# Attention super-slots of 32 instead of 16 units, with context banks shared with the projections and both output halves behind all twelve projections

## The chip, the cores and the metric

The kernel runs on one core of a Trainium2 chip. A core has five engines that work side by side, each through its own instructions in order: TensorE (PE in the views; PEld is its weight load), VectorE (DVE), ScalarE (ACT), GpSimd (POOL) and SyncE (SP), whose queue issues the DMA transfers. They wait for one another by semaphores. The metric is the device time of one execution in microseconds.

## The reference

64 samples of 64 tokens with 256 features pass through a small attention block (called z below) and then two cross-attention layers and an MLP. The change touches the two layers:

```python
h = layer_norm(x) * scale + offset                       # 256 features
q = h @ wq + bq;  k = ctx @ wk + bk;  v = ctx @ wv + bv  # 16 heads of 128
k = concat([k, bias_k]);  v = concat([v, bias_v])        # one more key: 65
w = softmax(q @ k.T / sqrt(128))
x = x + concat_heads(w @ v) @ wo + bo
...
x = x + gelu(layer_norm(x) @ w_fc1 + b_fc1) @ w_fc2 + b_fc2
```

All is float32. A product of two matrices of full width is done as three matmuls of parts, hi x hi, hi x lo and lo x hi, where hi is the rounded operand (dtype fp32r) and lo the rest.

## The kernel before

Tokens go in 8 blocks of 512 (8 samples, in 4 pairs), each through layer 1, then each through layer 2: 16 blocks, each with 16 heads in 4 groups of 4. A *unit* is one sample and one head: 64 queries by 64 keys. The two samples of a pair lie in the two halves of the 128 partitions. The old kernel steps in *super-slots* U of two pairs and four heads, so 16 units; there are `STEPS` = 8 in a block and `LAST` = 128 in all. Each engine has its own program, a loop over U written by hand; nothing else sets the order.

TensorE in super-slot U: the first half of the logits (`logits(U, 0)`, L1243), the values of the slot before (`values(U - 1)`, L1259), the second half of the logits, six projections of six 512-column matmuls each (`project`, L1144; V and two Q, or two Q and four K, for the slots to come), and the output of the slot before (`output(U - 1)`, L1275, 24 matmuls of 256 columns). Logits and values run as 64x64 passes, four at a time in the four quarters of the array; each float32 matmul of this kind appears as two records. Once a block, `finish` (L1285) adds the bias key's value.

In eight slots, four at the start of each layer's life, a bias row `W` (L1190) is projected too; twice, parameters `R`.

PSUM has eight banks: two (`ps_pr`) take the projections by turns, two (`ps_l`) the logits, two (`ps_c`) the values, two (`ps_o`) the output. `bank_plan` writes down for each projection its bank and the use before, whose evacuation TensorE awaits.

VectorE (`super_slot` in its program) takes the logits' maximum (L974), subtracts it (L978), sums (L983) and normalises (L988, L989) what ScalarE has put through exp (L747), and transposes (L992, L993). SP then sends the probabilities in four transfers to where values read them. The context in PSUM is split by ScalarE (`cx_hi`, L735) and VectorE (`cx_lo`, L963); the latter stands behind the slot's own softmax. In the steps u = 2 and 3 of a block VectorE makes layer norm's statistics (L836, L840) and normalises (L846, L850) for the next block; GpSimd makes the inverse root between them (L534, L536). ScalarE and GpSimd split the weights of the next layer into hi (L638) and lo (L552) in the slots that the table `SPLITS` names, and the context block into `c_hi` (L644) and `c_lo` (L562) once a block. GpSimd also writes the bias key as a 65th column beside the keys (L543).

The MLP's first product for block 0 (`F`, tiles 0 to 7) is projected in the last two slots, its tiles 0 to 3 put by and taken through gelu later. The second product is L1321.

Of the kernel before, what the change touches and what calls it, by code (L numbers as in the profile page):

```python
# [15 lines left out]
F32 = mybir.dt.float32  # L16
# [43 lines left out]

RAW = 4
FIRST_TILES = (0, 1, 4, 5, 2, 3, 6, 7)
BIAS_ROWS = {0: 0, 1: 1, 2: 2, 4: 3, 61: 4, 63: 5, 65: 6, 67: 7}
PARAMETERS = {59: 1, 123: 2}

def projections(U):
    n, ph = U // 2, U % 2
    at = HG * n + HG
    if U < LAST - 2:
        uses = ([("V", HG * n + p) for p in range(PAIRS)] + [("Q", at), ("Q", at + 1)] if ph == 0
                else [("Q", at + 2), ("Q", at + 3)] + [("K", at + h) for h in range(HG)])
    elif U == LAST - 2:
        uses = [("V", HG * n + p) for p in range(PAIRS)] + [("F", 0), ("F", 1)]
    else:  # L80
# [26 lines left out]
SPLITS = {0: [("v", 1), ("o", 0)], 1: [("k", 2)], 2: [("q", 3), ("v", 2), ("o", 1)], 3: [("k", 3), ("o", 2)], 4: [("v", 3)], 5: [("o", 3)],  # L107
# [3 lines left out]

# [32 lines left out]
def build(nc, x, ctx, ctx_t, zw, zb, weights, rows, bo, b2, out):  # L144
# [39 lines left out]
    pt_sb, _ = sp.put("pt_sb", [P, 2 * HG, Q])  # L184
    q_sb, shared_at = sp.put("q_sb", [P, 6, TOK])
# [4 lines left out]
    cx_hi, _ = sp.put("cx_hi", [P, 2, HG * P], F32R, cx_at)  # L190
    cx_lo, _ = sp.put("cx_lo", [P, 2, HG * P], F32R, cx_at + PART)
    sp.at = cx_at + 2 * PART
    k_sb, _ = sp.put("k_sb", [P, HG, 2 * PAIRS, KEYS])
    s_sb, _ = sp.put("s_sb", [P, 2 * HG, KEYS])
# [1185 lines left out]
```

## Time and profile before

| | us |
|---|---|
| median of three runs (2080.8 to 2087.56) | 2082.89 |
| the profiled execution | 2086.33 |
| its span, first to last instruction | 2084.7 |
| TensorE busy | 2046.9 (98%) |
| VectorE busy | 1111.9 (53%) |
| ScalarE busy | 1055.3 (51%) |
| GpSimd busy | 307.4 (15%) |

The profile is of one execution; its rows have a start, a duration, an engine, a line of the kernel, and out<-in by the program's names. Durations of matmuls overlap, since they are pipelined: the time between two starts tells their pace. A bracket at a row's end tells how long the engine had been idle and what released it.

### The profile page before, as it was taken

To read this page: it belongs to the slowest core of one execution; us is meant where nothing else is said; L and a number is where in the kernel's file an instruction comes from. 1 tells how busy PE (TensorE), PEld (TensorE's weight loads), DVE (VectorE), ACT (ScalarE), POOL (GpSimd) and SP (SyncE) were. 2 spreads that over 40 slices of the span, in tenths; PEclk is the share of its full clock that TensorE was granted. 3 is DMA by queue.
4 is the path that set the end of the run, shared out by engine and by line. 5 is a ranking of instruction groups with operands and counts; after the bars stand their busy time and mean duration, and the time that the engine had idled before them with its cause. 6 is when DMAs were issued, how large, how long until landed. Compare 5 with 4: busy or idle time off the path is not lost.

```text
span 2084.7 us, 61754 instructions
## 1 busy us (share of the span) xinstructions
PE 2046.9 (98%) x27403; PEld 1775.4 (85%) x27403; DVE 1111.9 (53%) x2134; ACT 1055.3 (51%) x1861; POOL 307.4 (15%) x275
## 2 busy tenths in 40 slices
PE   8988999999999999999999999999999999998999
PEld 5776888888888888888888888888888888887998
DVE  6895755454545454544555444444454545455564
ACT  6886454444444444445554444444444444444654
POOL 6882310000000000001320000000000000111121
PEclk9999999999999999999999999999999999999999
DMA  4532111111111111113421111111111111223432
GB/s 142 185 85 65 24 41 41 43 42 43 42 44 42 42 41 36 43 43 104 121 64 42 44 42 43 42 44 42 42 42 44 42 44 42 55 55 89 135 107 71
DMA packets 317683, 125.01 MB, mean 60 GB/s; under 512 B 253004, under 2 KB 302570, under 8 KB 317418
## 3 DMA queue, kind: packets, MB, share of 16 engines
q1 hardware_dynamic: 317418, 121.07, 22.3%
q8 instruction: 216, 3.54, 0.7%
q14 instruction: 49, 0.40, 0.1%
HBM read 73.83 MB, written 29.36 MB: 49 GB/s over the span
## 4 chain that ended last, share of the span: by engine, by line
PE 92%; DVE 3%; POOL 3%; issue 1%; ACT 1%; DMA 0%; SPq 0%; DVEq 0%; ACTq 0%; POOLq 0%
PE ps_pr L1144 55%; PE ps_o L1275 17%; PE ps_l L1243 7%; PE ps_c L1259 6%; PE ps_o L1321 4%; POOL z_xn L529 1%; PE ps_l L1101 1%; POOL z_sn L530 1%; DVE z_nmx L817 1%; PE ps_o L1136 1%; PE ps_pr L1091 1%; POOL z_rs L525 0%; DVE s_sb L989 0%; PE ps_o L1285 0%; DVE z_p L823 0%
## 5 line engine op out<-in xcount | busy, mean ns | idle before, releaser
L974 DVE TENSOR_REDUCE small<-ps_l 128x8 f32<-128x520 f32 x128 | 89.6, 700 | 593.4 <-PE ps_l L1243 593.4
L735 ACT ACTIVATE cx_hi<-ps_c 128x512 fp32r<-128x512 f32 x254 | 137.9, 595 | 404.7 <-PE ps_c L1259 404.7
L1275 PE MATMUL ps_o<-w_hi_o,cx_hi 128*128 128x256 f32 x1016 | 286.4, 282 | 4.8 <-DVE cx_lo L963 4.8
L1275 PE MATMUL ps_o<-w_lo_o,cx_hi 128*128 128x256 f32 x1016 | 285.5, 281 | 0.0
L1275 PE MATMUL ps_o<-w_hi_o,cx_lo 128*128 128x256 f32 x1016 | 285.0, 280 | 0.0
L658 ACT ACTIVATE k_sb<-ps_pr,prm 128x512 f32<-128x512 f32 x256 | 176.3, 689 | 172.6 <-PE ps_pr L1144 172.6
L1144 PE MATMUL ps_pr<-h_hi,w_hi_q 128*128 128x512 f32 x640 | 257.6, 403 | 2.7 <-DVE h_lo L877 1.2
L1144 PE MATMUL ps_pr<-h_hi,w_lo_q 128*128 128x512 f32 x640 | 250.1, 391 | 0.0
L654 ACT ACTIVATE q_sb<-ps_pr,prm 128x512 f32<-128x512 f32 x256 | 176.5, 690 | 143.9 <-PE ps_pr L1144 140.6
L1144 PE MATMUL ps_pr<-h_lo,w_hi_q 128*128 128x512 f32 x640 | 249.1, 389 | 0.0
L662 ACT ACTIVATE v_sb<-ps_pr 128x512 f32<-128x512 f32 x256 | 153.2, 598 | 175.7 <-PE ps_pr L1144 175.7
L1144 PE MATMUL ps_pr<-w_hi_v,c_hi 128*128 128x512 f32 x512 | 207.0, 404 | 0.0
L1275 PEld LDWEIGHTS ps_o<-w_hi_o,cx_hi 128*128 128x128 f32 x1016 | 192.1, 189 | 13.3 <-issue 4.8
L1144 PE MATMUL ps_pr<-w_hi_v,c_lo 128*128 128x512 f32 x512 | 200.1, 391 | 0.0
L1144 PE MATMUL ps_pr<-w_lo_v,c_hi 128*128 128x512 f32 x512 | 199.4, 389 | 0.0
L1144 PE MATMUL ps_pr<-c_hi,w_hi_k 128*128 128x512 f32 x512 | 199.3, 389 | 0.0
L1144 PE MATMUL ps_pr<-c_hi,w_lo_k 128*128 128x512 f32 x512 | 199.3, 389 | 0.0
L1144 PE MATMUL ps_pr<-c_lo,w_hi_k 128*128 128x512 f32 x512 | 199.2, 389 | 0.0
L1275 PEld LDWEIGHTS ps_o<-w_lo_o,cx_hi 128*128 128x128 f32 x1016 | 192.5, 189 | 4.7
L1275 PEld LDWEIGHTS ps_o<-w_hi_o,cx_lo 128*128 128x128 f32 x1016 | 192.3, 189 | 0.0
L1243 PE MATMUL ps_l<-k_sb,q_sb 64*64 64x65 f32 x8192 | 172.0, 221 | 0.9 <-issue 0.8
L983 DVE TENSOR_REDUCE small<-s_sb 128x8 f32<-128x520 f32 x128 | 89.0, 695 | 150.7 <-ACT s_sb L747 150.7
(155 smaller groups left out, 3828.2 us busy)
## 6 DMA issues: line engine op xcount, KB each, us to landing
x_st<-x_scratch SPq DMA_DIRECT2D x41, 512.0 KB, 3.8
pt_sb<-s_sb SPq DMA_DIRECT2D x512, 32.0 KB, 2.0
x_turned<-x_st SPq DMA_DIRECT2D x68, 128.0 KB
x_t<-x_turned SPq DMA_DIRECT2D x17, 512.0 KB, 3.7
ct_st<-ctx_t SPq DMA_DIRECT2D x16, 512.0 KB, 4.7
x_scratch<-x_st SPq DMA_DIRECT2D x16, 512.0 KB, 3.0
w_raw_q<-weights SPq DMA_DIRECT2D x12, 512.0 KB, 5.4
z_x<-x SPq DMA_DIRECT2D x32, 128.0 KB, 2.3
```

The costliest lines, as they stand in the source:

```text
L529: e.tensor_scalar(z_xn[:], z_x[:, i % ZX, :], z_mv[:, par, 0, 0:1], z_rs[:, par, 0:1], ALU.subtract, ALU.mult).then_inc(S.z_norm_x, 1)
L654: e.activation(q_sb[:, place(idx), :], ps_pr[bank][:], ACT.Identity, bias=parameter(0, layer)[:, head:head + 1]).then_inc(S.q_ev, 1)
L658: e.activation(k_sb[:, idx % HG, :, 0:Q], ps_pr[bank][:].rearrange("p (a c) -> p a c", c=Q), ACT.Identity, bias=parameter(1, layer)[:, hea ...
L662: e.activation(v_sb[:, idx % PAIRS, :], ps_pr[bank][:], ACT.Copy).then_inc(S.v_ev, 1)
L735: e.activation(by_batch(context(U)[0], b), ps_c[b][:].rearrange("p (s q) -> p s q", q=Q), ACT.Copy).then_inc(S.cxhi_done, 1)
L974: e.reduce_max(four(mx), logits, AX.X).then_inc(S.max_done, 1)
L983: e.reduce_sum(sm, s_sb[:], AX.X).then_inc(S.sum_done, 1)
L1144: ins = e.matmul(dst, a, b, start=(n == 0), stop=(n == len(terms) - 1))
L1243: ins = e.matmul(ps_l[64 * b:64 * b + 64, i, KEYS * j:KEYS * j + KEYS], q_sb[rows, place(HG * n + j), t:t + Q], k_sb[rows, j, 2 * (p0 + i) ...
L1259: ins = e.matmul(ps_c[b][64 * c:64 * c + 64, o:o + Q], v_sb[r, p0 + i, k:k + 64], pt_sb[r, HG * i + hh, :], start=True, stop=True, skip_gr ...
L1275: ins = e.matmul(ps_o[ph][:, D * i:D * i + D], a[:, i, P * hh:P * hh + P], b[:, hg, D * hh:D * hh + D], start=(hg == 0 and i == 0 and hh = ...
L1321: ins = e.matmul(ps_o[p // 2][:, D * (p % 2):D * (p % 2) + D], g[:, j, t], w, start=(p % 2 == 0 and j == 0 and n == 0), stop=(j == FT - 1 ...
```

## The change

A super-slot now holds all four pairs and four heads, so 32 units; `STEPS` is 4 and `LAST` 64. Its twelve projections (four V, Q and K) stand in one run. The order on TensorE becomes values of the first two pairs, logits (first half), values of the other two, logits (second half), twelve projections, both output halves. The values no longer have banks of their own: `ps_pr` and `ps_c` form one ring of four, through which values (kind "C") and projections go in turn, so that a projection may wait for `cx_lo`. The contexts have two buffers, one for each half. The bias key has no column any more: its key is taken off the other keys' bias beforehand, so its logit is 0; VectorE takes the maximum with 0 and writes the negated maximum as its entry. On VectorE `cx_lo` of the slot before now comes ahead of the softmax, and layer norm's statistics and normalisation both stand in step 1, behind the softmax and the bias row. The last tiles of F are projected behind the outputs, and all eight go through gelu straight from PSUM. `SPLITS`, `BIAS_ROWS` and SP's loads have the slot numbers halved. The MLP's first product uses the four banks too.

The rows below are the engines' instructions in program order; [waits ...] names the semaphores awaited ahead of one. On TensorE, from the last output matmul of a slot to the first projection of the next, before:

```order
L1275 MATMUL ps_o<-w_lo_o,cx_hi 128x256
L1275 MATMUL ps_o<-w_hi_o,cx_lo 128x256
L1243 MATMUL ps_l<-k_sb,q_sb 64x65 [waits bias_col,sub_done,k_ev,q_ev]
L1243 MATMUL ps_l<-k_sb,q_sb 64x65 x15
L1259 MATMUL ps_c<-pt_sb,v_sb 64x64 [waits cxlo_done,v_ev,pt_ld1]
L1259 MATMUL ps_c<-pt_sb,v_sb 64x64 x31
L1243 MATMUL ps_l<-k_sb,q_sb 64x65 [waits half_done]
L1243 MATMUL ps_l<-k_sb,q_sb 64x65 x15
```

and now:

```order
L1243 MATMUL ps_o<-w_lo_o,cx_hi 128x256
L1243 MATMUL ps_o<-w_hi_o,cx_lo 128x256
L1228 MATMUL ps_pr<-pt_sb,v_sb 64x64 [waits k_ev,v_ev,pt_ld1]
L1228 MATMUL ps_pr<-pt_sb,v_sb 64x64 x31
L1211 MATMUL ps_l<-k_sb,q_sb 64x64 [waits sub_done,k_ev,q_ev]
L1211 MATMUL ps_l<-k_sb,q_sb 64x64 x31
L1228 MATMUL ps_c<-pt_sb,v_sb 64x64 [waits k_ev,w_ev,v_ev,pt_ld1]
L1228 MATMUL ps_c<-pt_sb,v_sb 64x64 x31
L1211 MATMUL ps_l<-k_sb,q_sb 64x64 [waits half_done]
L1211 MATMUL ps_l<-k_sb,q_sb 64x64 x31
```

`k_sb,q_sb` are the logits, `pt_sb,v_sb` the values. The values moved to the front, write `ps_pr` and `ps_c` by turns, and the first projection `ps_pr<-w_hi_v,c_hi` waits for `cxlo_done`, the end of `cx_lo` on VectorE.

On VectorE, from the end of a softmax near the start of layer 1, before (the normalisation stands a slot later, behind that slot's softmax and `cx_lo`):

```order
L993 STREAM_TRANSPOSE s_sb<-s_sb 128x8x64
L963 TENSOR_TENSOR cx_lo<-ps_c,cx_hi 128x8x64 [waits cxhi_done] x2
L903 TENSOR_TENSOR bw_f<-ps_pr,bw_f 17x256 [waits w_ev,w_mm]
L903 TENSOR_TENSOR bw_f<-ps_pr,bw_f 17x256 [waits w_ev] x3
L836 BN_STATS st_52<-x_st 128x6 [waits x_ld]
L836 BN_STATS st_52<-x_st 128x6 x3
L840 BN_AGGR mv<-st_52 128x2 [waits st_done]
L840 BN_AGGR mv<-st_52 128x2 x3
```

and now, up to the next softmax's first reduction:

```order
L963 STREAM_TRANSPOSE s_sb<-s_sb 128x16x64
L867 TENSOR_TENSOR bw_f<-ps_c,bw_f 17x256 [waits w_ev,w_mm]
L867 TENSOR_TENSOR bw_f<-ps_c,bw_f 17x256 [waits w_ev] x3
L793 BN_STATS st_52<-x_st 128x6 [waits x_ld]
L793 BN_STATS st_52<-x_st 128x6 x3
L797 BN_AGGR mv<-st_52 128x2 [waits st_done]
L797 BN_AGGR mv<-st_52 128x2 x3
L803 TENSOR_SCALAR x_st<-x_st,mv,rstd 128x256 [waits rs_done]
L803 TENSOR_SCALAR x_st<-x_st,mv,rstd 128x256 x3
L807 STREAM_TRANSPOSE x_st<-x_st 128x1024 [waits xn_done]
L929 TENSOR_TENSOR cx_lo<-ps_pr,cx_hi 128x8x64 [waits cxhi_done] x2
```

`bw_f` is the bias row, `st_52`, `mv` and L803 the layer norm. The normalisation moved from behind the next slot's `cx_lo` to a place ahead of it, and all four `cx_lo` stand ahead of that slot's softmax.

On GpSimd in the same stretch, before:

```order
L534 TENSOR_SCALAR rstd<-mv 128x4 [waits mv_done]
L536 TENSOR_TENSOR rstd<-rstd,mhalf 128x4 [waits eps_done]
L552 TENSOR_TENSOR w_lo_q<-w_raw_q,w_hi_q 128x1024 [waits wq_ok,wq_hi]
L552 TENSOR_TENSOR w_lo_v<-w_raw_v,w_hi_v 128x1024 [waits wv_ok,wv_hi]
L552 TENSOR_TENSOR w_lo_o<-w_raw_o,w_hi_o 128x1024 [waits w_mm,wo_ok,wo_hi]
L543 COPY k_sb<-prm 128x32 [waits prm_ok,qk_done]
L552 TENSOR_TENSOR w_lo_k<-w_raw_k,w_hi_k 128x1024 [waits wk_ok,wk_hi]
L552 TENSOR_TENSOR w_lo_o<-w_raw_o,w_hi_o 128x1024 [waits w_mm,wo_ok,wo_hi]
```

and now:

```order
L514 TENSOR_SCALAR rstd<-mv 128x4 [waits mv_done]
L516 TENSOR_TENSOR rstd<-rstd,mhalf 128x4 [waits eps_done]
L524 TENSOR_TENSOR w_lo_q<-w_raw_q,w_hi_q 128x1024 [waits wq_ok,wq_hi]
L524 TENSOR_TENSOR w_lo_v<-w_raw_v,w_hi_v 128x1024 [waits wv_ok,wv_hi]
L524 TENSOR_TENSOR w_lo_k<-w_raw_k,w_hi_k 128x1024 [waits wk_ok,wk_hi]
L524 TENSOR_TENSOR w_lo_o<-w_raw_o,w_hi_o 128x1024 [waits w_mm,wo_ok,wo_hi]
L524 TENSOR_TENSOR w_lo_v<-w_raw_v,w_hi_v 128x1024 [waits wv_ok,wv_hi]
```

The `w_lo` rows are the splits of layer 1's weights. Four of them now stand in a row behind the inverse root (`rstd`), where three stood, and the bias key's copies into `k_sb` are gone.

The diff's core:

```diff
-STEPS = 2 * GROUPS
+STEPS = GROUPS
 LAST = ALL * STEPS
...
+BIAS_ROWS = {0: 0, 1: 1, 2: 2, 3: 3, 30: 4, 31: 5, 32: 6, 33: 7}
+PARAMETERS = {29: 1, 61: 2}
...
+def values_of(U, half):
+    return [("C", 4 * U + 2 * half + b) for b in range(2)]
...
 def bank_plan():
 
-    seq = list(PROLOGUE)
+    plan, held = {}, {}
+
+    def add(use, bank):
+        plan[use] = bank, held.get(bank)
+        held[bank] = use
+
+    for n, use in enumerate(PROLOGUE):
+        add(use, n % 2)
+    n = 2
+    for U in range(LAST + 1):
+        uses = values_of(U - 1, 0) + values_of(U - 1, 1) if U > 0 else []
+        uses = uses + (projections(U) if U < LAST else [("F", j) for j in range(4, FT)])
+        for use in uses:
+            add(use, n % 4)
+            n += 1
+    return plan
...
-SPLITS = {0: [("v", 1), ("o", 0)], 1: [("k", 2)], 2: [("q", 3), ("v", 2), ("o", 1)], 3: [("k", 3), ("o", 2)], 4: [("v", 3)], 5: [("o", 3)],
+SPLITS = {0: [("v", 1), ("k", 2), ("o", 0)], 1: [("q", 3), ("v", 2), ("k", 3), ("o", 1)], 2: [("v", 3), ("o", 2)], 3: [("o", 3)],
+          28: [("q", 0), ("k", 0)], 29: [("v", 0), ("q", 1), ("k", 1)], 30: [("v", 1), ("q", 2), ("k", 2)],
...
                 g, u = U // STEPS, U % STEPS
-                if U % 2 and U < LAST - 1:
-                    bias_columns(U // 2 + 1)
-                if u == 2:
+                if u == 1:
                     rstd_of(g + 1)
...
-                if u == 6 and g + 1 < ALL:
+                if u == 3 and g + 1 < ALL:
                     context_low(g + 1)
                 for n, group in SPLITS.get(U, []):
                     split_low(n, group, stage_of(U))
...
-                e.activation(by_batch(context(U)[0], b), ps_c[b][:].rearrange("p (s q) -> p s q", q=Q), ACT.Copy).then_inc(S.cxhi_done, 1)
+            def context_high_of(U, half, b):
+                e.wait_ge(S.pv_done, 2 * U + (half + 1))
+                ge(e, S.o_done, 2 * U + half - 1)
+                bank = PLAN[("C", 4 * U + 2 * half + b)][0]
+                e.activation(by_batch(cx_hi[half], b), ps[bank][:].rearrange("p (s q) -> p s q", q=Q), ACT.Copy).then_inc(S.cxhi_done, 1)
+
+            def contexts_high(U):
+                for half in range(2):
+                    for b in range(2):
+                        context_high_of(U, half, b)
 
             def super_slot(U):
                 g, u = U // STEPS, U % STEPS
                 uses = projections(U)
                 if U >= 1:
-                    context_high_of(U - 1, 0)
-                    context_high_of(U - 1, 1)
-
...
+                evac(uses[0])
+                evac(uses[1])
                 e.wait_ge(S.sub_done, U + 1)
                 e.activation(s_sb[:], s_sb[:], ACT.Exp, scale=SCALE).then_inc(S.exp_done, 1)
+                evac(uses[2])
+                evac(uses[3])
+                if u == 3 and g + 1 < ALL:
+                    context_high(g + 1)
+                if u == 0 and g > 0:
+                    bias_high(g - 1)
                 if U < LAST - 1:
-                    for n, use in enumerate(uses[1:]):
+                    for use in uses[4:]:
                         evac(use)
...
+                    if idx == LAYERS:
+                        ins.then_inc(S.prm_ok, 1)
+                    else:
+                        ins.then_inc(S.prm_raw, 1)
+                        e.wait_ge(S.prm_raw, idx + 1)
+
+                        e.tensor_tensor(parameter(1, idx), parameter(1, idx), parameter(2, idx), ALU.subtract).then_inc(S.prm_ok, 1)
...
             def super_slot(U):
                 g, u = U // STEPS, U % STEPS
-                hg, ph = u // 2, u % 2
+                if u == 1 and g > 0:
+                    x_out(g - 1)
+                if U >= 1:
+                    contexts_low(U - 1)
+
                 e.wait_ge(S.qk_done, U + 1)
-                e.reduce_max(four(mx), logits, AX.X).then_inc(S.max_done, 1)
+                e.reduce_max(mx, logits, AX.X).then_inc(S.max_done, 1)
                 e.wait_ge(S.max_done, U + 1)
+                e.tensor_scalar(mx, mx, 0.0, None, ALU.max).then_inc(S.mxz_done, 1)
+                e.wait_ge(S.mxz_done, U + 1)
                 if U > 0:
                     e.wait_ge(pt_ld[(U - 1) % 2], ((U - 1) // 2 + 1) * 64)
-                e.tensor_tensor(s_sb[:].rearrange("p (a h) c -> p a h c", a=2), logits,
-                                four(mx).unsqueeze(3).to_broadcast([P, 2, HG, KEYS]), ALU.subtract).then_inc(S.sub_done, 1)
-                if u == 1 and g > 0:
-                    x_out(g - 1)
+                e.tensor_scalar(s_sb[:, :, Q], mx, -1.0, None, ALU.mult)
+                e.tensor_tensor(s_sb[:, :, 0:Q], logits, mx.unsqueeze(2).to_broadcast([P, PAIRS * HG, Q]), ALU.subtract).then_inc(S.sub_done, 1)
...
+                ge(e, S.pv_done, 2 * U)
                 e.transpose(pt_sb[:], s_sb[:, :, 0:Q])
                 e.transpose(s_sb[:, :, 0:Q], s_sb[:, :, 0:Q]).then_inc(S.turned, 1)
-                if U >= 1:
-                    context_low_of(U - 1)
                 if u == 0 and g > 0:
                     bias_low(g - 1)
                 for use in projections(U):
-                    if use[0] != "F":
+                    if use[0] in "WR":
                         evac(use)
+                if u == 1:
+                    ln_stats(g + 1)
+                    ln_normalise(g + 1)
                 if u == 2:
-                    ln_stats(g + 1)
-                if u == 3:
-                    ln_normalise(g + 1)
-                if g + 1 == ALL and u == 4:
-                    m_stats(1)
-                if g + 1 == ALL and u == 5:
-                    m_normalise(1)
-                if u == 5:
                     x_low(g + 1)
...
-            def values(U):
+
                 e.wait_ge(pt_ld[U % 2], (U // 2 + 1) * 64)
-                e.wait_ge(S.v_ev, PAIRS * n + (p0 + 2))
-                ge(e, S.cxlo_done, 2 * U)
+                e.wait_ge(S.v_ev, PAIRS * U + PAIRS)
+                banks = [PLAN[use][0] for use in values_of(U, half)]
+                for use in values_of(U, half):
+                    if PLAN[use][1] is not None:
+                        e.wait_ge(*evac_of(PLAN[use][1]))
...
-            for U in range(LAST - 1):
+            for U in range(LAST):
+                if U > 0:
+                    values(U - 1, 0)
                 logits(U, 0)
                 if U > 0:
-                    values(U - 1)
+                    values(U - 1, 1)
                 logits(U, 1)
-                for use in projections(U):
+                uses = projections(U)
+                for use in uses:
                     project(use)
-                if U >= 1:
-                    output(U - 1)
+                if U > 0:
+                    output(U - 1, 0)
+                    output(U - 1, 1)
                 if U % STEPS == 0 and U > 0:
                     finish(U // STEPS - 1)
...
+            values(LAST - 1, 0)
+            values(LAST - 1, 1)
+            for j in range(4, 6):
+                project(("F", j))
+            output(LAST - 1, 0)
+            output(LAST - 1, 1)
             finish(ALL - 1)
+            for j in range(6, FT):
+                project(("F", j))
...
-                        e.wait_ge(S.m_gelu, b * FT + (j - 1))
-                        m_fc1(b, j, (j + M_BANK) % 2)
+                        e.wait_ge(S.m_gelu, b * FT + j - 3)
+                        m_fc1(b, j, (j + M_BANK) % 4)
```

## Rows read from the trace of the kernel before

**Rows 1.** The page, part 1: busy time, share of the span, instructions.
```profile
PE 2046.9 (98%) x27403; PEld 1775.4 (85%) x27403; DVE 1111.9 (53%) x2134; ACT 1055.3 (51%) x1861; POOL 307.4 (15%) x275
```

**Rows 2.** Timeline of TensorE, one super-slot: start, duration (us), line, out<-in.
```profile
601.08 0.39 PE L1144 MATMUL ps_pr<-w_hi_v,c_lo 128*128 128x512 f32 x1
...
604.03 0.28 PE L1275 MATMUL ps_o<-w_hi_o,cx_hi 128*128 128x256 f32 x1
...
606.72 0.28 PE L1275 MATMUL ps_o<-w_hi_o,cx_lo 128*128 128x256 f32 x1
606.92 0.70 PE L1243 MATMUL ps_l<-k_sb,q_sb 64*64 64x65 f32 x32
607.44 1.11 PE L1259 MATMUL ps_c<-pt_sb,v_sb 64*64 64x64 f32 x64
608.37 0.65 PE L1243 MATMUL ps_l<-k_sb,q_sb 64*64 64x65 f32 x32
608.95 0.50 PE L1144 MATMUL ps_pr<-h_hi,w_hi_q 128*128 128x512 f32 x1
609.29 0.39 PE L1144 MATMUL ps_pr<-h_lo,w_hi_q 128*128 128x512 f32 x1
```

**Rows 3.** Timeline of TensorE where it waits; brackets: idle before, releaser.
```profile
203.26 1.16 PE L1259 MATMUL ps_c<-pt_sb,v_sb 64*64 64x64 f32 x64 [1.05 <-DMA pt_sb<-s_sb]
...
243.09 0.35 PE L1275 MATMUL ps_o<-w_hi_o,cx_hi 128*128 128x256 f32 x1 [1.89 <-DVE cx_lo L963]
...
247.55 0.64 PE L1243 MATMUL ps_l<-k_sb,q_sb 64*64 64x65 f32 x28
...
1044.86 0.39 PE L1275 MATMUL ps_o<-w_hi_o,cx_hi 128*128 128x256 f32 x1 [0.73 <-DVE cx_lo L963]
...
1863.11 0.50 PE L1144 MATMUL ps_pr<-h_hi,w_hi_q 128*128 128x512 f32 x1 [0.71 <-issue]
```

**Rows 4.** The same timeline at the end of the two attention layers.
```profile
1893.37 0.50 PE L1144 MATMUL ps_pr<-h_hi,w_hi_q 128*128 128x512 f32 x1 [0.79 <-ACT g_raw L667]
...
1898.52 0.39 PE L1275 MATMUL ps_o<-w_hi_o,cx_hi 128*128 128x256 f32 x1 [2.13 <-DVE cx_lo L963]
...
1903.02 1.17 PE L1259 MATMUL ps_c<-pt_sb,v_sb 64*64 64x64 f32 x64
...
1913.66 0.55 PE L1321 MATMUL ps_o<-w_hi_q,g_hi 128*128 128x256 f32 x1 [3.25 <-issue]
```

**Rows 5.** Timeline of VectorE near the start (226 to 249 us), and a transpose.
```profile
227.86 1.78 DVE L903 TENSOR_TENSOR bw_f<-ps_pr,bw_f 17x256 f32<-17x256 f32 x4 [1.98 <-PE ps_pr L1190]
229.56 1.39 DVE L836 BATCH_NORM_STATS2 st<-x_st 128x6 f32<-128x256 f32 x4
230.99 0.38 DVE L840 BATCH_NORM_AGGREGATE mv<-st 128x2 f32<-128x6 f32 x4
...
242.87 5.64 DVE L846 TENSOR_SCALAR x_st<-x_st,mv,rstd 128x256 f32<-128x256 f32 x4
...
1845.91 1.25 DVE L850 STREAM_TRANSPOSE x_st<-x_st 128x1024 f32<-128x1024 f32 x1
```

**Rows 6.** Timeline of GpSimd, same stretch.
```profile
231.46 0.23 POOL L534 TENSOR_SCALAR rstd<-mv 128x4 f32<-128x4 f32 x1 [14.05 <-DVE mv L840]
231.78 1.03 POOL L536 TENSOR_TENSOR rstd<-rstd,mhalf 128x4 f32<-128x4 f32 x1
...
242.95 2.38 POOL L552 TENSOR_TENSOR w_lo_k<-w_raw_k,w_hi_k 128x1024 fp32r<-128x1024 f32 x1 [2.42 <-ACT w_hi_k L638]
245.29 2.42 POOL L552 TENSOR_TENSOR w_lo_o<-w_raw_o,w_hi_o 128x1024 fp32r<-128x1024 f32 x1
```

**Rows 7.** VectorE's groups by line: count, busy us, mean ns, idle before.
```profile
L963 DVE TENSOR_TENSOR cx_lo<-ps_c,cx_hi 128x512 fp32r<-128x512 f32 x254 | 158.8, 663 | 0.0
```

**Rows 8.** ScalarE's groups, the same view.
```profile
L735 ACT ACTIVATE cx_hi<-ps_c 128x512 fp32r<-128x512 f32 x254 | 137.9, 595 | 404.7 <-PE ps_c L1259 404.7
...
L644 ACT ACTIVATE c_hi<-ct_st 128x1024 fp32r<-128x1024 f32 x16 | 16.9, 1055 | 0.0
```

More of the change, by code:

```diff
@@ L189, in build @@
     cx_at = sp.at + W_OFF + OFF
[L190 to L194, printed above, removed]
+    cx_hi = [sp.put("cx_hi", [P, 2, HG * P], F32R, cx_at + 2 * PART * half)[0] for half in range(2)]
+    cx_lo = [sp.put("cx_lo", [P, 2, HG * P], F32R, cx_at + 2 * PART * half + PART)[0] for half in range(2)]
+    sp.at = cx_at + 4 * PART
+    k_sb, _ = sp.put("k_sb", [P, HG, 2 * PAIRS, Q])
+    s_sb, _ = sp.put("s_sb", [P, PAIRS * HG, KEYS])
     pbt_sb, _ = sp.put("pbt_sb", [P, TOK], F32R)
@@ L954, in x_out, with contexts_low @@
                 ins.then_inc(S.xout_done, 1)
-            logits = ps_l[:, :, 0:HG * KEYS].rearrange("p a (h c) -> p a h c", h=HG)
-            four = lambda a: a.rearrange("p (a h) -> p a h", a=2)
-            def context_low_of(U):
-                for b in range(2):
-                    e.wait_ge(S.cxhi_done, 2 * U + (b + 1))
-                    hi, lo = (by_batch(t, b) for t in context(U))
-                    e.tensor_tensor(lo, ps_c[b][:].rearrange("p (s q) -> p s q", q=Q), hi.bitcast(F32), ALU.subtract).then_inc(S.cxlo_done, 1)
+            logits = ps_l[:].rearrange("p a (s c) -> p (a s) c", c=Q)
+            by_pair = lambda a: a.rearrange("p (a h) -> p a h", a=PAIRS)
+            def contexts_low(U):
+                for half in range(2):
+                    for b in range(2):
+                        e.wait_ge(S.cxhi_done, 4 * U + 2 * half + (b + 1))
+                        bank = PLAN[("C", 4 * U + 2 * half + b)][0]
+                        hi, lo = by_batch(cx_hi[half], b), by_batch(cx_lo[half], b)
+                        e.tensor_tensor(lo, ps[bank][:].rearrange("p (s q) -> p s q", q=Q), hi.bitcast(F32), ALU.subtract).then_inc(S.cxlo_done, 1)
             def bias_low(g):
@@ L1188, in project @@
                     for hh in range(HG):
-                        ins = e.matmul(ps_pr[bank][32 * hh:32 * hh + H + 1, 0:D], lmat[:, HG * group + hh, :], w_raw["o"][:, group, D * hh:D * hh + D],
+                        ins = e.matmul(ps[bank][32 * hh:32 * hh + H + 1, 0:D], lmat[:, HG * group + hh, :], w_raw["o"][:, group, D * hh:D * hh + D],
                                        start=True, stop=True, skip_group_check=True)
@@ L1194, in m_fc1 @@
             def m_fc1(b, j, bank):
-                three(ps_pr[bank][:], [(cols("q", c, j), (h_hi[:, c, :], h_lo[:, c, :])) for c in range(DC)]).then_inc(S.m_fc1, 1)
+                three(ps[bank][:], [(cols("q", c, j), (h_hi[:, c, :], h_lo[:, c, :])) for c in range(DC)]).then_inc(S.m_fc1, 1)
             z_project(0)
@@ L1339, in _ @@
                     for p in range(2):
-                        m_fc2(b, p, tiles(b)[first:end])
+                        m_fc2(b, p, range(first, end))
                 for p in range(2, PAIRS):
```

226 lines of the change are left out of this document (78 added, 148 removed), and 5 rows, old and new, of the table SPLITS.

## The prediction

> **What bounds the kernel now.** I read the page's first part, then TensorE's timeline over one super-slot, then the places where that timeline shows idle time, and last VectorE and GpSimd at those places. The page has TensorE busy for 98% of the span and the next engine near half [rows 1]. The reader should take from it that nothing is won by making another engine faster; time can come only from what TensorE itself spends between matmuls, or from the few places where it stands.
>
> One old super-slot on TensorE [rows 2]: 512-column projections follow each other at 2.95 us for 13, or 0.227 each; 256-column output matmuls at 2.69 us for 23, or 0.117 each; the values, 64 small records that run four at a time, take 0.93 us, so 0.058 for a set of four. That is the pace inside a group. At the borders it is slower. From the last output matmul to the first logits pass 0.20 instead of 0.117 (+0.08). The first half of the logits, 8 sets, takes 0.52 where 8 x 0.058 gives 0.465 (+0.055). The second half takes 0.58 (+0.115). The first projection takes 0.34 instead of 0.227 (+0.11). Between logits and values there is no extra. So the switch to 64x64 passes and back costs **0.365 us per super-slot**, 128 times.
>
> Apart from that TensorE waits in few places. Near the start: 1.05 us for the probabilities' DMA, 1.89 for cx_lo, and after the second the 24 output matmuls take 4.46 us instead of 24 x 0.117 = 2.8 (+1.6), with the records lengthening as they do at half clock [rows 3]. Later 0.73 and 0.71 [rows 3]. At the end 0.79, 2.13, outputs of 4.50 us (+1.6 again), and 3.25 before the last stage [rows 4], after which I count another 1.6, an estimate from the two others. Together 15.4 us.
>
> **The change, part by part.**
>
> *Half as many borders.* All matmuls remain: 72 projections' worth, 48 outputs and 128 sets of four per 32 units. The logits lose their 65th column; the sets of 65 and of 64 columns go at the same pace within the rows' reading [rows 2], so I take nothing for it (0.2 us in all at most). Values, logits, values, logits now stand together once per 32 units, with one entry and one exit: 63.5 x 0.365 = **23.2 us less**.
>
> *Old waits.* The first values had only half a slot's projections over the softmax; now they have all twelve, 16.4 us. The outputs come last in a slot, a full projection run behind cx_lo, so the waits for cx_lo go. At the end F6 and F7 are projected behind the last output, over gelu, and fill the 3.25 us. **15.4 us less.** What is late next there: F4 takes the bank of the first context half, which needs a copy (0.60) and a subtraction (0.66) [rows 7, 8] while the other values run (0.93): about 0.5 us more.
>
> *Contexts share four banks with the projections.* V0 of each slot now waits for cx_lo of the first context. From the slot's start: values, logits, values, logits 3.9 us; the context is ready for the copy at 1.2, copied at 1.8, subtracted at 2.5. V0's weights load at 3.7. So the cover is 1.2 us, and only if ScalarE and VectorE come to it at once. In a plain slot they do: the previous slot's softmax (two reductions, two full-width operations, two transposes, each about 1.25 at 1024 columns by the transpose of [rows 5]) ends near 14.5 of 26. ScalarE's last evacuation ends near 21.3.
>
> *Layer norm moved in front of cx_lo.* Statistics and normalisation both run in step 1 of a block, on VectorE, behind the bias row's evacuation, and cx_lo of the next slot is queued behind them. In a plain block this ends at about 20 and hides. It does not hide where weights are split: GpSimd does the rstd, which VectorE waits for, and the splits stand right behind it. In [rows 5] four normalisations took 5.64 us while two splits ran [rows 6]: the first two were held for a split's 2.4 us each. After the change, in slot 1, four splits are ready, so all four are held. Count from the end of the slot's projections. TensorE has the bias row (0.5), 48 outputs (5.6) and the four parts (3.9): V0 at 10.1. VectorE has 0.5 until the row is there, its evacuation 1.8, statistics 1.8 [rows 5], rstd with hand-overs 1.4 [rows 6], 4 x 2.42 = 9.7, transpose 1.25 [rows 5], first cx_lo 0.66 [rows 7]: 17.1. **Wait: 7.0**, and 1.6 at half clock behind it. Slot 29 has three splits and no bias row, but new parameters (about 0.8): 13.7 against 9.6, **wait 4.1**, plus 1.6. Slot 33 has one split, and the row's last step (about 1): 12.1 against 10.1, **2.0**. Slot 61 has one split and no row: 9.2 against 9.6, nothing. Slot 1 itself begins with three splits in front of the context copies on ScalarE (each about 1.05, the 1024-column copy of [rows 8]): 0.8. With the 0.5 of the tail, **17.6 us more**.
>
> *Things at nothing.* The clamp at zero and the negation are 16 columns wide on VectorE, inside a softmax with some 11 us to spare. The probabilities go out as four transfers of double size and have the same 11 us. The bias columns leave GpSimd, which has time. If all these lost their cover, the price is 63 us for each us that values start late. SP's reloads of v wait for a slot's fourth projection, before the softmax ends, so the probabilities queued behind them are not held.
>
> *The context's low half, once a block.* It is issued after V3's evacuation, and K0 of the next block waits for it. From the slot's start: softmax's subtraction ends at 7.9, exp at 9.0, two evacuations 10.2, c_hi 11.3 (1.055, [rows 8]), c_lo 2.4 like a split of the same shape [rows 6]: 13.7. VectorE's normalising multiply may hold it for 0.5. K0's weights load at 14.7. No wait, with 0.5 to 1.0 to spare.
>
> **Sum**, against the profiled execution of 2086.33 us (span 2084.7, the rest lies outside): -23.2 - 15.4 + 17.6 = -21, so 2065.3. The median of the runs is 3.4 lower than that execution; 2082.89 - 21 = **2062 us**.
>
> **A rule of the Trainium skill at this place.** In [rows 5, 6] a normalisation that began 0.08 us ahead of a split was held to the split's end all the same (its four took 5.64). The page "SBUF — State Buffer", section "Who interferes with whom", says that a tensor_scalar may take the port pair that VectorE and GpSimd share, that whoever issues first has it for the whole instruction, and that the other blocks. Row and rule agree that one blocks for the whole of the other; on who goes first the row speaks against the rule as I read it. By the rule, VectorE would win wherever its wait for rstd ends before GpSimd's next split is issued. That is the first rival.
>
> **Rivals.** *VectorE goes first at the three places.* If the normalisations run ahead of the splits, VectorE's path in slot 1 is 17.1 - 9.7 + 1.4 (four short ones, an estimate from 5.64 less two splits) = 8.8, below 10.1. Nothing waits: 2062 - 16 = 2046. For it: hand-overs of a tenth of a us decide. Against it: the split stands directly behind the rstd on GpSimd, while VectorE must first see the semaphore, and the row above.
>
> *K0 waits for c_lo in every block* (slower). If GpSimd can start only when VectorE's transposes are over as well, c_lo ends 2.5 us later than with the multiply alone, at 16.6: 1.9 late. There are 15 such places, 15 us for each us late: 2062 + 29 = 2091. It decides from 2.4 us beyond my placing on: there the gain is gone. Against it: c_lo needs only one engine that it has, and the splits beside a softmax kept 2.4 us in [rows 6].
>
> *The borders do not shrink.* The 0.365 may belong not to the switch but to the amount of small passes, which stays: 2062 + 23 = 2085, no change. Against it: logits to values and back shows no extra [rows 2].
>
> **How the numbers follow.** Forecast 2062: 0.74, its own spread 2052 to 2073 from the sizes of the waits. VectorE first, 2046: 0.13. Borders stay, 2085: 0.08. K0 waits, 2091: 0.05. A measurement of this kernel tells about 0.3% (6 us) from no change. Faster: 0.74 + 0.13 = 0.87; same 0.08; slower 0.05. The range takes in the forecast's spread and the first rival, which leaves 0.13 and some edges out: 2045 to 2073.
>
> **What would show it.** TensorE's new slot should be 26.05 to 26.15 us long, with one +0.06 at its first set, one +0.11 behind the last logits, one +0.11 at the first projection, one +0.08 behind the outputs. In slots 2, 30 and 34 V0 should stand for about 7, 4 and 2 us, released by cx_lo, with normalisations of about 2.5 us on VectorE before it. No idle time at K0 in a block's last slot, none at values. The last stage should begin without idle time. If V0 waits in plain slots too, or the plain slot is longer than 26.3, the prediction is wrong in its first term; if the three waits are missing, in its third.

## The result: 2141.93 us, slower, and the profile after

| | before | after |
|---|---|---|
| median, us | 2085.22 | 2141.93 (2138.2 to 2148.75) |
| ratio to before, 95% interval | | 1.0278 (1.0244 to 1.0311) |
| profiled execution, its span | 2086.33, 2084.7 | 2138.2, 2136.6 |

Forecast were 2062 us, 2045 to 2073, and faster at 0.87. The kernel is 80 us off that, on the other side. (The median of before is now one of four executions; the forecast had three of them.)

The page of after, parts 1 and 3:

```profile
PE 2036.2 (95%) x27403; PEld 1773.3 (83%) x27403; DVE 1079.0 (51%) x1752; ACT 1042.7 (49%) x1793; POOL 292.1 (14%) x211
...
q8 instruction: 216, 3.54, 0.7%
```

Against [rows 1] TensorE is 10.7 us less busy, yet the span is 52 us longer: TensorE stands. The view of waits says on what (engine and tile waited with, what released it: us in all, times, longest):

```profile
PE ps_l L1211 <- issue: 34.1, 28, 2.3
PE ps_pr L1228 <- issue: 14.4, 15, 1.4
PE ps_c L1228 <- issue: 8.2, 7, 1.8
PE ps_pr L1112 <- DVE cx_lo L929: 7.2, 2, 6.7
...
PE ps_c L1112 <- issue: 4.2, 3, 2.0
...
PE ps_c L1112 <- DVE cx_lo L929: 3.1, 2, 2.7
```

The cx_lo lines are the forecast waits. The `issue` lines are nearly all new (before had three such waits, 4.8 us in all): no engine and no data released TensorE. The timeline of TensorE shows where, in the run of small passes of one slot; its last two rows are the two ends of another slot:

```profile
655.93 1.16 PE L1228 MATMUL ps_c<-pt_sb,v_sb 64*64 64x64 f32 x64
656.91 1.11 PE L1211 MATMUL ps_l<-k_sb,q_sb 64*64 64x64 f32 x64
657.84 0.89 PE L1228 MATMUL ps_pr<-pt_sb,v_sb 64*64 64x64 f32 x46
659.57 0.50 PE L1228 MATMUL ps_pr<-pt_sb,v_sb 64*64 64x64 f32 x18 [0.84 <-issue]
659.86 1.15 PE L1211 MATMUL ps_l<-k_sb,q_sb 64*64 64x64 f32 x64
660.94 0.50 PE L1112 MATMUL ps_c<-w_hi_v,c_hi 128*128 128x512 f32 x1
...
1554.96 0.50 PE L1112 MATMUL ps_c<-w_hi_v,c_hi 128*128 128x512 f32 x1
...
1581.02 0.50 PE L1112 MATMUL ps_c<-w_hi_v,c_hi 128*128 128x512 f32 x1
```

```
slot       10     11     12     13     14     15     16     17
number  11969  12737  13505  14273  15041  15809  16577  17345
gap us   1.06   0.97   1.35   0.95   0.83   1.42   1.33   1.06
```

They lie 768 = 3 x 256 apart, and each of the 52 stops of this kind over 0.8 us, from number 7617 to 52417, leaves 193 when divided by 256. Most slots have 757 to 768 instructions, so the stop wanders through the run of small passes by up to 11 places a slot. Of the 52, 49 lie inside the runs, with one more of 0.52 us in slot 1: 67.5 us. Three lie right behind the runs (1.86, 2.42 and 1.23): 5.5 us. Together 73.0; the forecast for one profiled execution was 2065.3, and 2065.3 + 73.0 = 2138.3, beside the 2138.2 measured. That it meets so closely is partly luck, since the waits for cx_lo came out 2.7 us smaller and the clock behind some stops was low (granted 0.57 from 334.80 to 338.00, behind the 2.42), but the missing time is this.

The 216 transfers of the instruction queue (3.54 MB, so 16 KB each; TensorE has some 55,400 instructions, 216 times 256 and a rest) fit that: pages of 256. In the DMA records a page comes in from 684.77 to 685.65 and TensorE starts again at 687.21. Over the 52 stops a page's transfer takes 0.98 us (median), TensorE starts 1.39 after it, and from one page's first instruction to the next one's it is 3.2 us, while 256 instructions of small passes need 1.95 us of their own. Over all pages of this execution TensorE never begins one less than 1.20 us after its transfer has ended.

Not every run of 512 stands. In 13 of the 63 the first page border lies 6 to 36 instructions behind the run's start; there the next page's transfer starts 0.1 to 1.2 us before TensorE begins the page ahead of it, and no gap exceeds 0.3 us. In 49 it lies 45 or more behind; there the transfer starts 0.5 to 2.0 us after, and the gap is 0.8 to 2.5 us. (Slot 1, at 36, is between: 0.14 after, 0.52.) Why the transfer starts earlier in the first group is not shown.

The Trainium skill, page "Runtime: NRT & Kernel Launch", section "Instruction fetch mechanics", says that instructions come in blocks of 256, the next one while the present one runs, and that this is mostly hidden. The blocks agree. Hidden it is not, where 256 instructions are over in 1.95 us. The page also gives TensorE room for 2048 instructions; no run here shows so much ahead: in after a page's transfer starts between 4.7 us before and 3.4 us behind the first instruction of the page ahead of it, so it comes about one page ahead.

### The profile page after: what moved, and what is told of

The parts are those of the page before. It is cut to its first block, busy times and chain, and to the rows that moved or that the text cites. A ratio compares the mean times of both kernels' runs of the same rounds, so it can differ in the third digit from the quotient of the medians.

```text
span 2136.6 us, 60738 instructions
## 1 busy us (share of the span) xinstructions
PE 2036.2 (95%) x27403; PEld 1773.3 (83%) x27403; DVE 1079.0 (51%) x1752; ACT 1042.7 (49%) x1793; POOL 292.1 (14%) x211
## 3 DMA queue, kind: packets, MB, share of 16 engines
q8 instruction: 216, 3.54, 0.7%
## 4 chain that ended last, share of the span: by engine, by line
PE 89%; issue 4%; DVE 4%; POOL 3%; ACT 1%; DMA 0%; SPq 0%; DVEq 0%; POOLq 0%; ACTq 0%
PE ps_c L1112 27%; PE ps_pr L1112 27%; PE ps_o L1243 16%; PE ps_l L1211 6%; PE ps_o L1290 4%; PE ps_c L1228 3%; PE ps_pr L1228 3%; POOL z_xn L509 1%; DVE x_st L803 1%; POOL z_sn L510 1%; DVE z_nmx L774 1%; PE ps_l L1069 1%; PE ps_o L1104 0%; POOL z_rs L505 0%; PE ps_pr L1059 0%
## 5 line engine op out<-in xcount | busy, mean ns | idle before, releaser
L1211 PE MATMUL ps_l<-k_sb,q_sb 64*64 64x64 f32 x8192 | 153.2, 219 | 35.0 <-issue 34.1
L1211 PEld LDWEIGHTS ps_l<-k_sb,q_sb 64*64 64x64 f32 x8192 | 138.6, 135 | 39.3 <-issue 39.1
L627 ACT ACTIVATE k_sb<-ps_pr,prm 128x512 f32<-128x512 f32 x130 | 89.7, 690 | 87.9 <-PE ps_pr L1112 87.9
L1228 PE MATMUL ps_pr<-pt_sb,v_sb 64*64 64x64 f32 x4096 | 116.2, 220 | 14.5 <-issue 14.4
L623 ACT ACTIVATE q_sb<-ps_pr,prm 128x512 f32<-128x512 f32 x130 | 89.7, 690 | 81.2 <-PE ps_pr L1112 80.4
L1112 PE MATMUL ps_pr<-h_hi,w_hi_q 128*128 128x512 f32 x324 | 126.5, 391 | 1.7 <-DVE h_lo L834 1.2
L627 ACT ACTIVATE k_sb<-ps_c,prm 128x512 f32<-128x512 f32 x126 | 86.9, 690 | 84.5 <-PE ps_c L1112 84.5
L1112 PE MATMUL ps_pr<-h_lo,w_hi_q 128*128 128x512 f32 x324 | 126.2, 389 | 0.0
L1112 PE MATMUL ps_pr<-h_hi,w_lo_q 128*128 128x512 f32 x324 | 126.1, 389 | 0.0
L1112 PE MATMUL ps_c<-h_hi,w_lo_q 128*128 128x512 f32 x316 | 123.0, 389 | 0.0
```

Source lines behind the costliest of these rows:

```text
L623: e.activation(q_sb[:, idx % HG, :], ps[bank][:], ACT.Identity, bias=parameter(0, layer)[:, head:head + 1]).then_inc(S.q_ev, 1)
L627: e.activation(k_sb[:, idx % HG, :, :], ps[bank][:].rearrange("p (a c) -> p a c", c=Q), ACT.Identity, bias=parameter(1, layer)[:, head:hea ...
L1112: ins = e.matmul(dst, a, b, start=(n == 0), stop=(n == len(terms) - 1))
L1211: ins = e.matmul(ps_l[64 * b:64 * b + 64, i, o:o + Q], q_sb[rows, j, t:t + Q], k_sb[rows, j, 2 * pair + b, :], start=(half == 0 and x == 0 ...
L1228: ins = e.matmul(ps[banks[b]][64 * c:64 * c + 64, o:o + Q], v_sb[r, pair, k:k + 64], pt_sb[r, HG * pair + hh, :], start=True, stop=True, s ...
```

## The experiments

Theory A: a page of 256 instructions is asked for when the one before it begins, and a run of 512 quick instructions overtakes that. Theory B: something at that place in the slot stops TensorE (another engine, a transfer, a bank), or the amount of small passes does.

**e1, shifted.** 128 instructions more, ahead of the loop:

```diff
+                    if idx == HG - 1:
+                        for n in range(64):
+                            e.matmul(dst, cols("k", 0, idx)[0], c_hi[:, 0, :], start=True, stop=True)
                     three(dst, [(cols("k", c, idx), (c_hi[:, c, :], c_lo[:, c, :])) for c in range(DC)])
```

> The changed kernel with 64 more matmuls of 512 columns in front of the last projection ahead of the loop, so 128 more TensorE instructions and about 14.5 us more work; the loop is untouched. Theory A (instructions reach TensorE in pages of 256, and a page is asked for only when the one before is begun): the stalls inside the run of 512 small passes stay at instruction numbers of the same remainder by 256, so each moves by 128 instructions within its slot. Slots 22 to 26 and 33 to 37, which stood 1.1 to 1.8 us at places 390 to 427, stand under 0.3 us; slots 3 to 9 and 50 to 54, which stood under 0.3 us, stand about 1.2 us at places 385 to 430. Time about 2141.9 + 14.5 + 3 = 2160. Theory B (another engine, a transfer or a PSUM bank stops TensorE at its place in the slot): every stall stays at its place in its slot, time 2156.

Measured 2158.85 us, in a single execution. The second half of slot 22's run in after, on TensorE's timeline:

```profile
795.73 1.13 PE L1228 MATMUL ps_pr<-pt_sb,v_sb 64*64 64x64 f32 x64
796.66 0.28 PE L1211 MATMUL ps_l<-k_sb,q_sb 64*64 64x64 f32 x2
798.02 1.16 PE L1211 MATMUL ps_l<-k_sb,q_sb 64*64 64x64 f32 x62 [1.08 <-issue]
```

and of e1 the same, then a stop in slot 52, which ran through in after:

```profile
820.78 1.13 PE L1231 MATMUL ps_pr<-pt_sb,v_sb 64*64 64x64 f32 x64
821.71 1.13 PE L1214 MATMUL ps_l<-k_sb,q_sb 64*64 64x64 f32 x64
...
1650.17 1.03 PE L1214 MATMUL ps_l<-k_sb,q_sb 64*64 64x64 f32 x53 [1.55 <-issue]
```

The work in those slots is the same; only the count ahead of them differs. Slots 22 to 26 and 33 ran through (none stood 0.35), 35 to 37 stood 0.5 to 0.6, and 3 to 9 and 50 to 54 stood 1.2 to 1.8 at places 389 to 419. Every stop of this kind kept its remainder of 193. (Slot 34 stands 2.1, for cx_lo.) The place in the slot is not what stops TensorE.

**e2, half the count.** Logits as 128x64, values as 64x128, two at a time:

```diff
-                                ins = e.matmul(ps_l[64 * b:64 * b + 64, i, o:o + Q], q_sb[rows, j, t:t + Q], k_sb[rows, j, 2 * pair + b, :],
+                            ins = e.matmul(ps_l[64 * b:64 * b + 64, half, o:o + Q], q_sb[:, j, t:t + Q], k_sb[:, j, 2 * pair + b, :],
...
-                                ins = e.matmul(ps[banks[b]][64 * c:64 * c + 64, o:o + Q], v_sb[r, pair, k:k + 64], pt_sb[r, HG * pair + hh, :],
+                            ins = e.matmul(ps[banks[b]][:, o:o + Q], v_sb[r, pair, k:k + K], pt_sb[r, HG * pair + hh, :],
```

> The changed kernel with the values as passes of 64 rows by 128 columns and the logits as passes of 128 rows by 64 columns, two at a time instead of four of 64 by 64: same work in the same order and place, half the instructions (256 instead of 512 in the run). Theory A: no stall inside the run in any slot, a slot of 26.1 us, time 2141.9 - 68 = 2072 (2066 to 2080), if two such passes at a time keep the pace of four. Theory B: stalls as before, 2142. If the new shapes do not run two at a time the run takes 7.4 instead of 3.9 us and the time is about 2300.

Measured 2189.43 us, 1.0512 (1.0496 to 1.0528). TensorE's timeline, half a run:

```profile
926.19 2.00 PE L1225 MATMUL ps_c<-pt_sb,v_sb 64*128 64x64 f32 x32
928.13 1.15 PE L1209 MATMUL ps_l<-k_sb,q_sb 128*64 128x64 f32 x32
```

No run has a stop in it, as A says; but the time missed. The 64x128 values take 1.93 us for 32 records, twice the 0.95 of the 64x64 ones: they start in pairs 7 ns apart, but a pair takes 0.112 us, where a set of four took 0.058. The 128x64 logits hold their pace, 1.08 with their borders. The price of the new values hides the gain, and as the run now takes 6.0 us instead of 3.9, it does not tell A from B by itself.

**e3, the run broken up**, with Q's projections ahead of V's:

```diff
-                    values(U - 1, 0)
-                logits(U, 0)
...
-                    values(U - 1, 1)
-                logits(U, 1)
-                for use in uses:
-                    project(use)
+                    logits(U, 0)
+                    logits(U, 1)
+                    for use in uses[0:2]:
+                        project(use)
+                    values(U - 1, 0)
+                    for use in uses[2:4]:
+                        project(use)
+                    values(U - 1, 1)
+                    uses = uses[4:]
```

> The changed kernel with its run of small passes broken up, instructions and shapes kept: both halves of the logits, two projections, values of the first two pairs, two projections, values of the other two, eight projections, outputs. Theory A: no run is longer than 256 instructions, so no stall inside one; two more borders per slot at about 0.25 each give 31 us back: 2141.9 - 68 + 31 = 2105 (2090 to 2115). Theory B (the values or logits themselves are stopped, wherever they stand): 2142 + 31 = 2173.

Measured 2220.1 us, 1.0659 (1.0643 to 1.0675). The waits of TensorE:

```profile
PE ps_c L1125 <- POOL c_lo L537: 48.6, 13, 3.7
PE ps_pr L1125 <- POOL c_lo L537: 7.5, 2, 3.7
...
PE ps_c L1241 <- issue: 2.1, 1, 2.1
```

Of the stops inside runs one is left, in the last slot, whose order was not changed. That is A's, against B. The time is a new wait's: V now comes later, so c_hi and c_lo of the next block do too, and K0 stands for c_lo in 15 blocks, 56 us, with a granted clock of 0.50, so 1.2 GHz, behind it (985.56 to 991.00; the last eight projections take 17.7 us in such a slot instead of 11.0). And a plain slot is 27.2 us instead of 26.06 (its logits start at 1027.12 and the next at 1054.37): the two further borders cost 0.6 each, not the 0.25 that I expected.

**e4, layer norm later.** The normalisation behind the next slot's cx_lo:

```diff
                     contexts_low(U - 1)
+                if u == 2:
+                    ln_normalise(g + 1)
...
                     ln_stats(g + 1)
-                    ln_normalise(g + 1)
```

> The changed kernel with VectorE's layer norm normalisation one slot later, behind cx_lo at the start of step 2 instead of at the end of step 1. The three waits for cx_lo (6.9, 2.9 and 0.6 us in slots 2, 30 and 34) go, and 1 to 3 us of half clock with them: 2141.9 - 12 = 2130. The stalls inside the runs of small passes stay as they are. If those waits were not set by the normalisation, 2142.

Measured 2146.99 us (2142.46 to 2149.85), against after's 2138.2 to 2148.75: no gain. Its waits:

```profile
PE ps_l L1212 <- issue: 39.5, 28, 2.7
PE ps_pr L1229 <- issue: 19.2, 18, 2.4
PE ps_c L1229 <- issue: 11.9, 8, 3.4
...
PE ps_c L1113 <- ACT v_sb L631: 2.5, 1, 2.5
...
PE ps_pr L1113 <- DVE cx_lo L929: 0.5, 1, 0.5
```

The cx_lo waits went from 10.3 to 0.5, as expected. A new one of 2.5 came (in slot 2 the normalisation now holds the softmax, and ScalarE's exp with it, ahead of v's evacuation), and the stops for pages in the runs sum to 82 instead of 67.5. They are not one size from one execution to the next (e1: 79), but the edit also moves a transfer: the 512 KB load of x_st, which comes behind the normalisation, now falls into the run of slot 55 and others. There the page's transfer starts 2.4 us after TensorE begins the page ahead of it instead of 0.8, behind that load, and the gap is 2.7 us instead of 1.1; in slots 11 and 63 it is 2.6 and 3.6 instead of 1.0 and 2.0.

**e5, aligned.** Waits that are long since met, to bring a slot to 768 instructions:

```diff
+PAD = {6: 7, 7: 9, 8: 1, 9: 9, 10: 11, 11: 9, 12: 1, 13: 9, 14: 11, 15: 9, 16: 1,
...
-                for use in uses:
+                for n, use in enumerate(uses):
+                    if n == 6:
+                        for _ in range(2 * PAD.get(U, 0) - 1):
+                            e.wait_ge(S.q_ev, HG * U + HG)
                     project(use)
```

> The changed kernel with 1 to 11 waits that are long since met put among the projections of most slots (352 instructions in all, no arithmetic), so that a slot has exactly 768 = 3 x 256 instructions on TensorE and page borders fall 19 instructions behind the start of the run of small passes and 3 behind its end, in slots 7 to 25 and 38 to 62; in slots 1 to 6 and 26 to 37 they lie elsewhere. Theory A (pages): no stall above 0.3 us inside the run in those 44 slots, which are 26.1 to 26.3 us long (26.7 to 26.9 with finish); of 67.5 us of stalls inside runs some 7 stay. The waits for cx_lo stay. Time 2141.9 - 60 + 4 = 2086 (2078 to 2094). Theory B (something at that place in the slot, or the amount of small passes): 2142, or a little more for the added instructions.

Measured 2092.2 us, 1.0040 (1.0026 to 1.0053) to before: some 50 us faster than after, without a matmul or another engine's instruction touched. (The table holds 330 instructions, not 352; the 613 waits that the loop writes become these 330, so its entries count instructions.) A run, and the waits:

```profile
516.05 1.16 PE L1229 MATMUL ps_c<-pt_sb,v_sb 64*64 64x64 f32 x64
517.03 1.11 PE L1212 MATMUL ps_l<-k_sb,q_sb 64*64 64x64 f32 x64
517.97 1.13 PE L1229 MATMUL ps_pr<-pt_sb,v_sb 64*64 64x64 f32 x64
518.90 1.13 PE L1212 MATMUL ps_l<-k_sb,q_sb 64*64 64x64 f32 x64
```

```profile
PE ps_pr L1113 <- DVE cx_lo L930: 7.3, 2, 6.8
PE ps_c L1113 <- issue: 6.3, 7, 2.0
...
PE ps_c L1113 <- DVE cx_lo L930: 4.4, 2, 2.6
...
PE ps_c L1229 <- issue: 3.9, 3, 1.7
```

Inside the runs 7.1 us are left of 67.5, 5.6 of them in slots 28 to 31 and 63, where the border lay elsewhere. This one decides: B has nothing for it. The page still begins and ends inside the run; with the border 19 instructions behind the run's start, its successor's transfer starts 0.3 to 1.2 us before TensorE begins it.

**e7, the logits alone in half the count** (e2's first edit).

> The changed kernel with the logits alone as passes of 128 rows by 64 columns, two at a time, which kept the pace in e2_half_count (1.08 us for a half with its borders, against 0.93 and 1.06); the values stay 64 by 64. The run has 384 instructions instead of 512. Theory A: a page inside the run lasts 2.5 us instead of 1.95, and two page borders fall into one run in half of the slots: some 27 stalls of 0.5 to 0.9 us, 18 us instead of 67.5, and 11 us for the borders: 2142 - 68 + 18 + 11 = 2103 (2093 to 2113). If the stalls went with the amount of work in small passes and not with the count of instructions, 2142 + 11.

Measured 2097.46 us, 1.0058 (1.0045 to 1.0071). The run has 384 instructions. The second half of the run in a slot whose border lay 254 instructions behind the run's start, and the stop in one where it lay 45 behind:

```profile
757.63 1.16 PE L1226 MATMUL ps_pr<-pt_sb,v_sb 64*64 64x64 f32 x64
758.73 1.15 PE L1209 MATMUL ps_l<-k_sb,q_sb 128*64 128x64 f32 x32
...
464.37 0.45 PE L1226 MATMUL ps_pr<-pt_sb,v_sb 64*64 64x64 f32 x11 [0.48 <-issue]
```

There are eight stops of more than 0.35 us, 5.7 us in all, where I expected 27 and 18 us; the runs without one take 4.35 us instead of 3.91, 0.44 for borders where I expected 0.18. The two misses nearly cancel. What A says of it holds: the same work in fewer instructions stops less, and only where two page borders fall into one run.

**e6 and e8, towards a faster kernel.** e6 is e5 with e4's edit.

> As e5_aligned, with the normalisation of the layer norm moved behind cx_lo as in e4_norm_later, so that the waits for cx_lo (10.4 us in slots 2, 30 and 34, and about 3 of half clock) go too. Theory A: e5_aligned - 12, so 2074 (2066 to 2082), under the kernel before. Theory B: 2147, as e4_norm_later.

Measured 2082.44 us, 0.9987 (0.9976 to 0.9997), 9.8 us under e5. In the profiled executions the cx_lo waits fall from 11.7 to 2.3 us, and the wait for v_sb comes as in e4, 2.6. 12.3 us of stops are left in the runs, the longest in slot 31. (They are not to be set against the 7.1 of e5: its profile is of the shortest of five executions, that of e6 of the longest of twelve.) The DMA view from 1020 to 1030 us (share of 16 engines in tenths, 40 equal slices; the queues; the issues):

```profile
DMA  5466699999999999985202000000000000300000
...
q1 hardware_dynamic: 807, 1.56, 43.1%
q8 instruction: 2, 0.03, 1.4%
issues: line engine op xcount, KB each, median us to landing
w_raw_k<-weights SPq DMA_DIRECT2D x1, 512.0 KB, 5.9
```

and TensorE there:

```profile
1027.56 1.44 PE L1230 MATMUL ps_c<-pt_sb,v_sb 64*64 64x64 f32 x43 [4.10 <-issue]
```

512 KB of weights fill the DMA engines to 1025; the page comes in from 1025.30 on, behind them, and TensorE waits 4.1 us. Slot 55 of e4 is like it, and so are the two longest stops in the runs of after, 2.5 and 2.4 us in slots 32 and 49: there too 512 KB land first, and the page's transfer starts 2.0 us after TensorE begins the page ahead of it, where the other stops have 0.5 to 1.4. That pages queue behind data is read off these places and was not tried apart.

e8 moves the border 6 instructions on and spreads layer 2's bias rows:

```diff
-BIAS_ROWS = {0: 0, 1: 1, 2: 2, 3: 3, 30: 4, 31: 5, 32: 6, 33: 7}
+BIAS_ROWS = {0: 0, 1: 1, 2: 2, 3: 3, 30: 4, 32: 5, 34: 6, 35: 7}
...
-          31: [("q", 3), ("k", 3), ("v", 2), ("o", 0)], 32: [("v", 3), ("o", 1)], 33: [("o", 2)], 34: [("o", 3)],
+          31: [("q", 3), ("k", 3), ("v", 2), ("o", 0)], 32: [("v", 3), ("o", 1)], 34: [("o", 2)], 35: [("o", 3)],
```

> As e6_aligned_norm, with the page border 25 instead of 19 instructions behind the start of the run (so 9 instead of 3 matmuls... 13 instructions behind its end, 0.7 us later), and layer 2's bias rows in slots 30, 32, 34 and 35 instead of 30 to 33 (with the two splits that wait for them one slot later), so that the border stays between 18 and 47 in slots 30 to 37 instead of falling to 4. Theory A: the stalls of 0.7 to 1.0 us at the first projection in every fourth slot (some 11 us) fall by 6 to 9 us, those of slots 31 to 36 by 3 us, the runs lengthen by at most 0.1 us each: 2082.4 - 8 = 2074 (2069 to 2080). If the border's place no longer matters: 2082.

Measured 2078.98 us, 0.9975 (0.9965 to 0.9985): the fastest here, 4 us under before. The stops at the first projection in every fourth slot are gone; those of slots 27 to 32 stay (3.5 us the longest). The gain on e6 is 3.5 us by the medians and 2.5 by the ratios to before (e8 ran on another chip), not 8, and the two intervals overlap.

## Why the prediction was wrong, step by step

- **The pace inside a group** is the step that failed. I read 0.058 us for a set of four from a run of 256 instructions [rows 2] and used it for one of 512; that instructions have to be supplied at that pace stood at nothing in the sum. In the run of 256 it holds, since the 120 slow instructions around it leave the next page time to come. The run of 512 has a page that begins and ends inside it, and in 49 of 63 runs that page lasts some 3.2 us and not 1.95. With the stops right behind the runs that put back 73 us, against the 23.2 that the borders gave.
- A sign of it was in my rows: "0.71 <-issue" at 1863.11 [rows 3]. Counted through, that is instruction 52161 of before, which leaves 193 by 256 too. I put it among waits that would go without asking why nothing released it.
- **Half as many borders**: right. The slot without a stop is 26.06 us (26.05 to 26.15 forecast). (Of sets of four there are 64 per 32 units, 256 records, and not 128; the sum did not use that number.)
- **Layer norm in front of cx_lo**: right in mechanism and nearly in size. VectorE and GpSimd in slot 1:

```profile
236.23 9.52 DVE L803 TENSOR_SCALAR x_st<-x_st,mv,rstd 128x256 f32<-128x256 f32 x4 [1.48 <-POOL rstd L516]
245.78 1.25 DVE L807 STREAM_TRANSPOSE x_st<-x_st 128x1024 f32<-128x1024 f32 x1
247.06 1.29 DVE L929 TENSOR_TENSOR cx_lo<-ps_pr,cx_hi 128x512 fp32r<-128x512 f32 x2
```

```profile
236.17 2.37 POOL L524 TENSOR_TENSOR w_lo_q<-w_raw_q,w_hi_q 128x1024 fp32r<-128x1024 f32 x1
238.49 2.41 POOL L524 TENSOR_TENSOR w_lo_v<-w_raw_v,w_hi_v 128x1024 fp32r<-128x1024 f32 x1
240.87 2.38 POOL L524 TENSOR_TENSOR w_lo_k<-w_raw_k,w_hi_k 128x1024 fp32r<-128x1024 f32 x1
243.21 2.39 POOL L524 TENSOR_TENSOR w_lo_o<-w_raw_o,w_hi_o 128x1024 fp32r<-128x1024 f32 x1
```

  Four normalisations beside four splits take 9.52 us (9.7 forecast), and V0 waits 6.9 from start to start (7.0; the view, which counts idle time, has 6.7). In slots 30 and 34 the gaps are 2.9 and 0.6 instead of 4.1 and 2.0; the stops for pages in those runs (1.2 and 1.6) had covered the rest.
- **VectorE goes first**: fell. The split starts at 236.17, the normalisation at 236.23, and the four normalisations end with the four splits.
- **K0 waits for c_lo**: not in after, no such line in its waits. e3 shows the mechanism (56 us) once V comes later.
- **The borders do not shrink**: fell, by the 26.06.
- **The tail**: the last stage starts without the 3.25 of [rows 4]; 0.5 for cx_lo stands at F4, as forecast.

## What to carry to other kernels

A pace read inside a short run holds for a longer one only if instructions can be supplied at that pace: count the instructions of the run, not only the work. A stop that nothing releases ("issue") and that comes at equal distances in instructions, not in time or in the program, is a page border in this kernel; where the work can't be had in fewer instructions, a few long-met waits among slow matmuls can place the borders. Before a kernel is changed to make quick passes stand together, look for such a stop in it: one was there.

## What the runs showed that I had not expected

- TensorE's instructions arrive in pages of 256. Where it stands, a page of small passes lasts 3.2 us (median of 52) and its own work is 1.95; it stood up to 4.1 us where 512 KB of weights were on the DMA engines. In after, where the page border lies decides how long it stands: 6 to 36 instructions behind the start of the run, at most 0.3 us (0.52 once); 45 and more, 0.8 us and more.
- Eleven instructions of long-met waits on TensorE's queue, put among the projections, cost nothing that can be seen: slots 10 and 14 of e5, with eleven each, take 26.08 and 26.07 us, against 26.06 without.
- Values as 64x128 passes take 1.93 us for 32 records (0.112 a pair), logits as 128x64 passes 1.08 with their borders.
- A border between small passes and projections was worth 0.6 us in e3, and 0.44 more per run in e7, where 0.365 for a whole slot was measured before.
